# The last block's sum taken from the accumulator, and its tower cut into pieces of 128 outputs

### What does this kernel compute?

```python
e = stack([tbl_f[ids[:, f]] for f in range(39)], axis=1)            # 1024 x 39 x 16
z0 = einsum('bid,bjd->bdij', e, e).reshape(B, D, 39 * 39)
cur0 = relu(einsum('bdk,kl->bld', z0, W0))                          # 128 maps
next_h, direct0 = split(cur0, 2, axis=1)
z1 = einsum('bid,bjd->bdij', e, next_h).reshape(B, D, 39 * 64)
cur1 = relu(einsum('bdk,kl->bld', z1, W1))
z = sum(concatenate([direct0, cur1], axis=1), axis=-1)              # over dims: 192 features
h = concatenate([z, dense_ctx], axis=1)                             # 208
h = maximum(h @ W_top1 + b_top1, 0.0)                               # 512
h = maximum(h @ W_top2 + b_top2, 0.0)                               # 256
y = h @ W_top3
```

### What was edited?

For the last block, VectorE no longer sums a ReLU output in `maps`: `relu1` of the last tile is left out, and four `scalar_tensor_tensor` instructions take max(acc, 0) of one dim each, straight from PSUM, and add it to the running sum in `feat_c`. Each waits for the one before by a semaphore. The last block's tower events have functions of their own: M's four pieces of 128 outputs lie in four banks (two of the slot, two of `hid`), the four `feat_d` matmuls are issued ahead of the wait for `feat_c`, and every piece has a semaphore step of its own. N loops over its inputs outside and its two output pieces (in two banks) inside, and waits for each input piece alone; Y waits for each of its two input pieces.

```diff
+        def last_block(e):
+            return events[e][1] == BLOCKS - 1
+        def top1_at(e, m):
+            return (slot_of(e)[:, m, P:2 * P] if m < PAIR else hid[:, m - PAIR, 0:P])
 ...
+            def sum_rest():
+                tile = TILES - 1
+                wait_split(dve, split_of[tile], 0)
+                dve.wait_ge(native_done, through("native", last["1", tile], 0))
+                dve.wait_ge(cur_part, 2 * BLOCKS)
+                dve.wait_ge(filled, through("fills", first["M", BLOCKS - 2], 0))
+                for d in range(DT):
+                    if d > 0:
+                        dve.wait_ge(last_sum, d)
+                    ins = dve.scalar_tensor_tensor(feat_c[:], acc[tile % 2][:, d * P:(d + 1) * P], 0.0,
+                                                   maps[:, 1, PART, :] if d == 0 else feat_c[:], ALU.max, ALU.add)
+                    ins.then_inc(cur_feats if d == DT - 1 else last_sum, 1)
 ...
-                if (q, at) == CUR_LAST and b > 0:
+                if (q, at) == CUR_LAST and b == BLOCKS:
+                    sum_rest()
+                elif (q, at) == CUR_LAST and b > 0:
 ...
+            def tower_pieces(e):
+                kind, b, _ = events[e]
+                if kind == "M":
+                    for m in range(TOP1 // P):
+                        act.wait_ge(last_top1, m + 1)
+                        act.activation(act1[:, m, :], top1_at(e, m), ACT.Relu,
+                                       bias=b1[:, m:m + 1]).then_inc(last_act1, 1)
+                    copy_y(e, b - 1, 0)
+                if kind == "N":
+                    for m in range(TOP2 // P):
+                        act.wait_ge(last_top2, m + 1)
+                        act.activation(act2[:, m, :], slot_of(e)[:, m, 0:P], ACT.Relu,
+                                       bias=b2[:, m:m + 1]).then_inc(last_act2, 1)
+                if kind == "Y":
+                    act.wait_ge(last_top3, 1)
+                    copy_y(e, b, 0)
 ...
-                    if last["1", tile] + 1 == e:
+                    if last["1", tile] + 1 == e and tile < TILES - 1:
                         relu1(tile, i)
 ...
+            def fill_pieces(e):
+                kind, b, _ = events[e]
+                if kind == "M":
+                    third_layer(e, b - 1, 0).then_inc(filled, 1)
+                    pe.wait_ge(dense_loaded, 16 * BLOCKS)
+                    pe.wait_ge(direct_feats, BLOCKS)
+                    for m in range(TOP1 // P):
+                        pe.matmul(top1_at(e, m), top1[:, 1, m * P:(m + 1) * P], feat_d[:], start=True, stop=False)
+                    pe.wait_ge(cur_feats, BLOCKS)
+                    for m in range(TOP1 // P):
+                        pe.matmul(top1_at(e, m), top1[:, 0, m * P:(m + 1) * P], feat_c[:], start=False,
+                                  stop=True).then_inc(last_top1, 1)
+                if kind == "N":
+                    for q in range(TOP1 // P):
+                        pe.wait_ge(last_act1, q + 1)
+                        for m in range(TOP2 // P):
+                            ins = pe.matmul(slot_of(e)[:, m, 0:P], top2[:, q, m * P:(m + 1) * P], act1[:, q, :],
+                                            start=(q == 0), stop=(q == TOP1 // P - 1))
+                            if q == TOP1 // P - 1:
+                                ins.then_inc(last_top2, 1)
+                if kind == "Y":
+                    for q in range(TOP2 // P):
+                        pe.wait_ge(last_act2, q + 1)
+                        ins = pe.matmul(slot_of(e)[0:1, 1, 0:P], top3[:, q:q + 1], act2[:, q, :],
+                                        start=(q == 0), stop=(q == TOP2 // P - 1))
+                    ins.then_inc(last_top3, 1)
 ...
-                if kind == "Y":
-                    third_layer(e, tile, i).then_inc(filled, 1)
+                if kind in TOWER and last_block(e):
+                    fill_pieces(e)
                     return
```

More of the change, by code:

```diff
@@ L348, in build @@
         y_ready = sem("y_ready")
+        last_sum = sem("last_sum")
+        last_top1 = sem("last_top1")
+        last_act1 = sem("last_act1")
+        last_top2 = sem("last_top2")
+        last_act2 = sem("last_act2")
+        last_top3 = sem("last_top3")
         stored = sem("stored")
@@ L735, in copy_y @@
                 act.copy(to, slot_of(e)[0:1, 1, 0:P]).then_inc(y_ready, 1)
+            def tower_pieces(e):
[14 more added lines that the diff above has]
+                    copy_y(e, b, 0)
             def tower(e, i):
                 kind, b, _ = events[e]
+                if last_block(e):
+                    tower_pieces(e)
+                    return
                 act.wait_ge(filled, through("fills", e, i))
```

### What does the profiler show before the change?

The page is one execution under the profiler, slowest core; times in us unless marked ns, Lnnn a source line. Parts: engine busy times, 40 slices in busy tenths (PEclk is TensorE's granted clock), DMA queues, the critical chain, the costliest instruction groups (busy, mean ns, idle before and its releaser), DMA issues.

```text
span 812.0 us, 10199 instructions
## 1 busy us (share of the span) xinstructions
PE 747.9 (92%) x2790; PEld 488.9 (60%) x2790; DVE 669.0 (82%) x622; ACT 479.9 (59%) x661; POOL 570.3 (70%) x436
## 2 busy tenths in 40 slices
PE   1018999999999999999999999999999999999997
PEld 1005556666666667666666667666666667666664
DVE  4006789997989889997989889997989889998984
ACT  0016456776667666766666667766666666666651
POOL 6767717888878887888878887888878874334341
PEclk8557999999999999999999999999999999999999
DMA  6008989899898999899899979999798989999690
GB/s 204 7 15 230 237 210 261 239 244 237 215 265 221 232 213 268 229 248 243 197 251 249 245 184 255 245 237 254 212 268 207 238 213 257 232 246 258 189 266 16
DMA packets 70927, 177.43 MB, mean 219 GB/s; under 512 B 22542, under 2 KB 27918, under 8 KB 70775
## 3 DMA queue, kind: packets, MB, share of 16 engines
q1 hardware_dynamic: 60919, 174.57, 83.1%
q0 software_dynamic: 9984, 2.58, 3.3%
HBM read 174.43 MB, written 2.63 MB: 218 GB/s over the span
## 4 chain that ended last, share of the span: by engine, by line
PE 90%; POOL 5%; issue 2%; DVE 1%; ACT 1%; DMA 0%; ACTq 0%
PE psum L855 38%; PE psum L897 14%; PE psum L865 11%; PE psum L904 7%; PE psum L837 6%; PE psum L872 6%; POOL rows L478 5%; PE psum L811 2%; PE psum L830 2%; PE psum L819 2%; PE psum L881 1%; PE psum L888 1%; PE psum L889 1%; PE psum L783 1%; DVE products L568 0%
## 5 line engine op out<-in xcount | busy, mean ns | idle before, releaser
L568 DVE TENSOR_TENSOR products<-products,psum 128x1024 f32<-128x1024 f32 x320 | 380.2, 1215 | 19.8 <-ACT psum L720 15.3
L478 POOL DMA_INDIRECT rows<-tbl_dram,ids_now x312 | 317.3, 1017 | 86.3 <-issue 72.5
L855 PE MATMUL psum<-products,w 128*128 128x512 f32 x728 | 343.7, 594 | 2.4 <-DVE products L568 2.4
L487 POOL TENSOR_TENSOR zl<-products,zh 128x1024 fp32r<-128x1024 f32 x90 | 214.2, 2380 | 120.9 <-ACT zh L707 120.5
L855 PEld LDWEIGHTS psum<-products,w 128*128 128x128 f32 x728 | 137.6, 189 | 111.4 <-issue 94.0
L701 ACT ACTIVATE zh<-psum 128x1024 fp32r<-128x1024 f32 (+1 forms) x128 | 117.3, 917 | 107.1 <-PE psum L837 107.1
L707 ACT CAST zh<-products 128x1024 fp32r<-128x1024 f32 x122 | 124.6, 1045 | 69.6 <-DVE products L568 69.6
L576 DVE TENSOR_TENSOR zl<-psum,zh 128x1024 fp32r<-128x1024 f32 x96 | 117.1, 1220 | 16.8 <-ACT psum L702 16.7
L702 ACT ACTIVATE psum<-psum 128x1024 f32<-128x1024 f32 (+1 forms) x128 | 116.2, 908 | 0.8
L897 PE MATMUL psum<-zh,w1h 128*128 128x512 f32 x244 | 108.2, 443 | 0.0
L837 PE MATMUL psum<-xsel,sel 104*128 104x512 f32 (+1 forms) x224 | 99.8, 517 | 3.8 <-DVE xsel L558 1.9
(11 more groups left out here) (62 smaller groups left out, 615.6 us busy)
## 6 DMA issues: line engine op xcount, KB each, us to landing
products<-x_dram SPq DMA_DIRECT2D x320, 256.0 KB, 5.5
products<-x_dram SPq DMA_DIRECT2D x640, 128.0 KB, 5.7
rows<-tbl_dram,ids_now POOLq DMA_INDIRECT x312
x_dram<-xrows SPq DMA_DIRECT2D x32, 80.0 KB
w<-w_dram SPq DMA_DIRECT2D x1, 1280.0 KB, 9.3
top<-top_dram SPq DMA_DIRECT2D x2, 512.0 KB, 10.5
products<-w0a_dram SPq DMA_DIRECT2D x1, 448.0 KB, 3.5
products<-w0b_dram SPq DMA_DIRECT2D x1, 448.0 KB, 4.0
```

The source lines that it names most:

```text
L478: pool.indirect_dma_start(rows[:, f * DIM:(f + 1) * DIM], None, tables[f], bass.IndirectOffsetOnAxis(ap=ids_now[:, f:f + 1], axis=0)).then ...
L487: pool.tensor_tensor(zl[:, lo(e), :], products[:, prod(e), :], zh[:, half(e), :].bitcast(F32), ALU.subtract).then_inc(low_p, 1)
L568: dve.tensor_tensor(to, to, hid[:, tile % 2:tile % 2 + 1, :].to_broadcast([P, PAIR, COLS]), ALU.mult).then_inc(multiplied, 1)
L855: ins = pe.matmul(acc[tile % 2], w1[:, c + n, :], products[:, prod(e), n * COLS:(n + 1) * COLS], start=(opens(e) and n == 0), stop=(closes ...
```

### How fast was the old version?

| | before |
|---|---|
| time, median of 3 runs | 814.29 us (812.99 to 820.65) |
| the profiled execution's own time, and its span | 814.05 us, 812.0 us |
| TensorE busy / VectorE / ScalarE / GpSimd | 92% / 82% / 59% / 70% |
| granted TensorE clock, 775.0 to 801.2 / 801.2 to 803.3 / 803.3 to 812.0 | 1.00 / 1.00 / 1.00 of full |
| TensorE busy in the same stretches | 26.20 of 26.20 / 0.53 of 2.10 / 4.64 of 8.70 us |

### Did it help?

Faster: a run takes 0.6% less time than it did.

| | before | with the change |
|---|---|---|
| time, median of 10 runs each | 814.53 us (812.99 to 821.52) | 810.41 us (809.42 to 813.05) |
| ratio, 95% interval | | 0.994 (0.9913 to 0.9967) |
| a second time, 13 and 10 runs | 814.11 us (813.08 to 824.98) | 810.57 us (809.00 to 818.66) |
| ratio, 95% interval | | 0.9946 (0.9906 to 0.9986) |
| first profiled execution: time, span | 814.05 us, 812.0 us | 813.05 us, 811.1 us |

The kernel became faster by 4.1 us in the first comparison and by 3.5 us in the second; the intervals reach from about 2.7 to 7.1 us and from 1.1 to 7.7 us. These differences are between medians; the ratios are not the quotients of the medians (0.9949 and 0.9956) and stand for gains of 4.9 and 4.4 us. The first profiled execution of the change was one of the two slowest of its ten runs, and its span is only 0.9 us under that of before.

What follows compares the result with a forecast made beforehand. After the last large matmul, a serial chain of about 9 us sets the end; savings of 0.55, 1.0, 1.3 and 0.6 us make 3.5 us in all, giving 810.8 us, range 808.8 to 813.2.

Steps and rivals of the forecast that it cites:

- feat_c's matmuls start about 0.55 us earlier: Tail, first layer: TensorE's third layer of the block before and feat_d matmuls end near 802.75 us; start 802.75 instead of 803.30.
- The estimate of a summing pass: Tail, VectorE's sum for feat_c: four accumulating passes of 0.29 us plus small hand-offs, 1.2 us, ending near 802.5 us.
- Half of the first layer's 2.04 us leaves the path: Tail, first layer: the feat_c matmuls take 1.02 us instead of 2.04, 1.0 us more saved.
- TensorE goes straight on into the second layer, 1.3 us saved: Tail, between first and second layer: ScalarE's four passes (1.15 us) run beside TensorE, saving 1.3 us with hand-offs.
- 0.6 us at the second layer's end: Tail's end: about half each of the two last ReLU passes (0.63 us) and third layer (0.61) overlaps, 0.6 us saved.
- Dearer hand-offs cannot turn the gain: Tail: 14 new hand-offs at 0.14 us are 2.0 us and still leave 812.8 us.
- The work before the tail might drift: The 801 us before the tail: drift as in the 820.65 us run, beyond the tail's 3.5 us, giving about 817 us.

### Why was the prediction right?

The main cause of the measured 3.5 to 4.1 us is the serial tail, from the end of the last large (512-column) matmul to the end of the last copy, which shrank from 9.16 to 5.69 us. The largest part of it, 1.92 us, is that ScalarE's ReLU passes now run beside TensorE's matmuls: with the whole change but every stage again waited for whole, the tail was 7.61 us. With the sum from the accumulator alone the tail was 8.57 us, and the time (814.70 beside 814.34 us) could not be told from that of before; with the tower by pieces alone the tail was 6.29 us and the time 811.24 us. The prediction was 810.8 us, 3.5 us less than before, all of it from the tail; 810.41 us was measured, and 810.57 us when timed again.

Point by point, against the second profiled execution with the change, in which VectorE's partial sums were done in time (in the first one they ended 0.28 us after the last large matmul, and the tail was 6.08 us):

- *feat_c's matmuls start about 0.55 us earlier, bound by TensorE's own work for the block before and for feat_d.* They started 1.62 us after the last large matmul instead of 2.09 us: 0.47 us. The estimate of a summing pass, 0.29 us from a VectorE copy of 128 columns out of PSUM, was met: 0.291 us. That TensorE and not the sum bounds this start held by little: the sum was over 0.25 us before it by the chain of waits but 0.08 us by the timeline, and where TensorE did wait for the sum (the tower by pieces alone) it began 0.06 us after it. The Trainium skill ("VectorE: DVE Perf Modes", section "The DRAIN you can't avoid") says of eight copies on VectorE that a semaphore after each made them no slower than one after the last alone. The trace agrees as far as it goes, with 0.02 us between a pass's end and the start of the next one that waits for it, though no run here had the passes without semaphores.
- *Half of the first layer's 2.04 us leaves the path.* feat_c's four matmuls took 0.96 us, 1.08 us less. With the feat_d matmuls held back until feat_c was there, the tail was 6.64 us, 0.95 us longer.
- *TensorE goes straight on into the second layer, 1.3 us saved.* Before, 1.31 us lay between the layers; now nothing does.
- *0.6 us at the second layer's end.* From the second layer's start to the third layer's start it took 2.83 us before and 2.23 us now: 0.60 us. The figure came right by luck, since its make-up was wrong: I had half of the third layer's 0.61 us hidden as well. The chain still shows it with its 0.61 us. What is hidden is the second layer's last 0.35 us (1.69 us of its 2.04 stay on the chain) and 0.25 us of the ReLU passes (0.38 us of 0.63 stay).
- *Dearer hand-offs cannot turn the gain.* They did not: TensorE's and ScalarE's steps by pieces cost nothing that shows on the chain, and taking them back made the tail longer, by 1.92 us.
- *The work before the tail might drift.* It does, both ways: over the seven profiled executions, of before, of the change and of its parts, the last large matmul ended between 800.64 and 806.75 us, with the same large matmuls ahead of it. This is more than the gain itself and wide enough to account for the width of the measured intervals; no run ties it to the change.

What stays open: the first comparison's 4.1 us is 0.6 us more than the tail's 3.47 us. The intervals (2.7 to 7.1 us and 1.1 to 7.7 us) hold the tail's gain, and the second comparison gave 3.5 us, so no gain outside the tail is shown, and none is ruled out. The ratios behind these intervals stand for 4.9 and 4.4 us, which leaves the same question open.

### What carries over to other kernels?

At the end of this kernel nothing was left to fill an engine's waits, so a chain of stages that each waited for the whole of the one before paid for every engine in turn. Cut into pieces with a bank and a semaphore step each, and with the inputs that come early accumulated first, it became nearly that of the busiest engine alone: of the 5.69 us that are left, 4.88 us are TensorE's matmuls; before, they were 4.69 of 9.16 us. That was worth 3.47 us of 9.16, and it could be added up from the rows of the chain before anything was built. When a change is small against the spread of the runs, judge it by its own stage in the trace, from one fixed event to the end: the spans of the first profile before and the first with the change differed by 0.9 us while the tails differed by 3.1 us.

### What did the runs show of the hardware that was not expected?

The end of the large work, which the change does not touch, moved by 6 us between executions. Late transfers of embedding rows to VectorE are the first thing to suspect, but the traces do not bear this out by themselves. In the kernel with the whole change but every stage waited for whole, whose last large matmul ended latest, at 806.75 us, VectorE waited 16.1 us for them between 100 and 780 us, in 20 waits:

```profile
DVE products L582 <- DMA products<-x_dram: 16.1, 20, 2.0
```

In the execution of before, which ended its large work 5.5 us earlier, these waits came to 0.7 us in the same stretch. But without the head start of the feat_d matmuls they came to 17.3 us, and the large work ended at 802.99 us; with the sum alone they came to 5.8 us, and it ended earliest of all, at 800.64 us. What sets the latest execution apart is that TensorE itself stood idle for 5.1 us of that stretch, against 1.8 us without the head start and 0.5 us in the five others. The chief wait of TensorE in it was for VectorE's `zl`:

```profile
PE psum L914 <- DVE zl L590: 2.3, 2, 1.3
```

What made VectorE late there, and whether the transfers did, stays open. Late transfers also reached the tail once: in the first profile with the change the chain goes through one of them, VectorE's partial sums ended 0.28 us after the last large matmul, and the tail took 6.08 us instead of 5.69 us.

A matmul stage also takes a little more of the chain when it starts after a wait than when it runs on from other matmuls: the same eight instructions took 1.16 us on the chain after the sum and 0.96 us behind TensorE's own work. In the timeline they lasted 1.16 and 1.13 us, so nearly all of the difference is overlap: the running stage began 0.17 us before the chain has the stage ahead of it end.
